# Making the output products of a slot's x and first activations in the edge layers, from stored rows

**Profiler page.** How to read it: one execution, slowest core, us unless ns; L and a number is a source line. 1 busy time by engine, 2 the same in 40 slices (tenths; PEclk the granted TensorE clock), 3 DMA queues, 4 the chain that set the end, 5 groups by cost and what they waited for, 6 DMA issues and landing times. The chain is left out here.

```text
span 2186.4 us, 45767 instructions
## 1 busy us (share of the span) xinstructions
PE 1849.5 (85%) x11647; PEld 1541.7 (71%) x11647; DVE 1505.6 (69%) x5481; ACT 1205.2 (55%) x2859; POOL 1576.4 (72%) x1586
## 2 busy tenths in 40 slices
PE   1999999999999999999576665777759988888874
PEld 1899999999999999999554443555546766666653
DVE  2477777777777777777667775999975656655653
ACT  0556556556556556556366664677754545555443
POOL 2777777777777777777477775777757677777755
PEclk9999999999999999999899998555559999999998
DMA  3555656656655655655467775555553222222200
GB/s 114 162 187 187 207 187 190 207 186 192 203 179 190 206 178 193 205 176 196 137 176 204 206 202 161 145 146 149 146 137 80 55 61 61 61 61 58 54 23 11
DMA packets 347747, 321.22 MB, mean 147 GB/s; under 512 B 79871, under 2 KB 259970, under 8 KB 347268
## 3 DMA queue, kind: packets, MB, share of 16 engines
q1 hardware_dynamic: 293684, 244.75, 34.6%
q0 software_dynamic: 50176, 74.55, 14.0%
q10 hardware_dynamic: 3808, 1.06, 0.2%
HBM read 138.65 MB, written 186.04 MB: 149 GB/s over the span
## 5 line engine op out<-in xcount | busy, mean ns | idle before, releaser
L1049 POOL DMA_INDIRECT gs_l<-y_table,src_row x392 | 394.5, 1006 | 152.9 <-issue 86.2
L1394 POOL DMA_INDIRECT out_dram<-fin_at,final_to x196 | 199.2, 1016 | 90.2 <-issue 51.8
L887 POOL DMA_INDIRECT gs<-in_x_dram,src_idx x196 | 189.7, 968 | 99.5 <-issue 58.8
L1062 PE MATMUL pt_l<-ident,gs_l 128*128 128x128 f32 x392 | 109.1, 371 | 176.1 <-DMA gs_l<-y_table,src_row 176.1
L1384 POOL DMA_INDIRECT gs_at<-x_table,src_row x196 | 198.6, 1013 | 76.9 <-issue 54.6
L907 POOL DMA_INDIRECT src_row<-row_of_node,src_word x196 | 197.7, 1009 | 59.7 <-issue 59.7
L898 POOL DMA_INDIRECT row_of_node<-slot_row,slot_to x196 | 194.6, 993 | 59.8 <-issue 59.5
L891 POOL DMA_INDIRECT gd<-in_x_dram,dst_idx x196 | 188.2, 960 | 59.7 <-issue 59.7
L1062 PEld LDWEIGHTS pt_l<-ident,gs_l 128*128 128x128 f32 x392 | 48.6, 171 | 250.3 <-issue 124.2
L616 PE MATMUL yb<-MG,r 128*128 128x128 f32 x1568 | 191.0, 275 | 0.0
L616 PEld LDWEIGHTS yb<-MG,r 128*128 128x128 f32 x1568 | 186.6, 192 | 2.5
(11 more groups left out here) (210 smaller groups left out, 5404.3 us busy)
## 6 DMA issues: line engine op xcount, KB each, us to landing
x_in<-in_x_dram SPq DMA_DIRECT2D x98, 256.0 KB
y_table<-y1s SPq DMA_DIRECT2D x98, 256.0 KB
y_table<-y2s SPq DMA_DIRECT2D x98, 256.0 KB
x_table<-x1s SPq DMA_DIRECT2D x98, 256.0 KB, 2.1
out_dram<-fins SPq DMA_DIRECT2D x98, 256.0 KB, 3.1
skip_in_l<-skip_rows SPq DMA_DIRECT2D x196, 128.0 KB
dst_wide<-dst_list SPq DMA_DIRECT2D x49, 256.5 KB
y_table<-rows_s SPq DMA_DIRECT2D x98, 128.0 KB
```

The costliest lines, as they stand in the source:

```text
L887: nc.gpsimd.indirect_dma_start(out=gs[h][:, j, :], out_offset=None, in_=a["x"], in_offset=bass.IndirectOffsetOnAxis(ap=m.src_idx[:, col:co ...
L1049: nc.gpsimd.indirect_dma_start(out=gs[q][:, j, :], out_offset=None, in_=src_table, in_offset=bass.IndirectOffsetOnAxis(ap=m.src_row[:, col ...
L1062: last = nc.tensor.transpose(pt[q % 2][:, j * P:(j + 1) * P], gs[q][:, j, :], m.ident[:, :])
L1394: nc.gpsimd.indirect_dma_start(out=out, in_=fin[q][:, j, :], in_offset=None, out_offset=bass.IndirectOffsetOnAxis(ap=m.final_to[:, col:col ...
```

**Old kernel.**

| | before |
|---|---|
| median of three runs | 2192.46 us (2186.35 to 2199.11) |
| profiled execution | 2188.06 us, span in the trace 2186.4 us |
| TensorE matmuls busy | 1849.5 us (85%) |
| GpSimd busy | 1576.4 us (72%) |
| VectorE busy | 1505.6 us (69%) |
| ScalarE busy | 1205.2 us (55%) |
| mean granted TensorE clock | 0.922 of full speed |

**Computes.**

```python
# edge_index = (src, dst); N = 50000, D = 128, E = 25000, all float32
xs, h = [x], x
for l in range(3):
    agg = segment_sum(h[src], dst, N)
    h = relu(((1 + eps[l]) * h + agg) @ W1[l] + b1[l]) @ W2[l] + b2[l]
    xs.append(h)
x = layernorm(x + concatenate(xs, -1) @ Wf + bf)
# attention: Q from x[src], K and V from x[dst], bias from edge_attr_64;
# softmax over the edges of one destination, 8 heads, then Wo
x = layernorm(x + attention(x, edge_attr_64, (src, dst)))
```

**Change tried.** In the first pass, the product of a slot's first activations with `MG1` is cut from 256 to 128 columns, and the product of its x with `W0f` is no longer made there. The pass stores the turned x (`xdT`) and the activations (`re`) of each unit in two new DRAM tensors, `slot_x` and `slot_r1`, in place of the rows in `skip_rows`. Layer 1 loads the activations (`own_in`) in place of `skip_rows` and multiplies them there by the right half of `MG1`, added in PSUM; one VectorE operation, the separate addition of `cf`, goes. Layer 2 loads x as well as `skip_rows` and multiplies it there by `W0f`. The stages of SyncE in the edge layers are written out in full, not as a loop. `settle` is one semaphore increment by the engine itself.

```diff
@@ first pass, SyncE: store(i)
-                    sp.dma_start(edge_rows(m.y1_table, edge + N), rows_s[h][:, :, 0:P]
+                    sp.dma_start(edge_rows(m.y1_table, edge + N), rows_s[h][:, :, :]
                                  ).then_inc(rows_stored[h], 16)
-                    sp.dma_start(edge_rows(m.skip_rows, edge), rows_s[h][:, :, P:2 * P]
-                                 ).then_inc(rows_stored[h], 16)
+                    sp.wait_ge(xdT_ready[h], i + 1)
+                    settle(sp, passed_sp)
+                    sp.dma_start(m.slot_x[:, bass.DynSlice(edge, ET)], xdT[h][:, :]).then_inc(xd_stored[h], 16)
+                    sp.wait_ge(re_ready[h], i + 1)
+                    settle(sp, passed_sp)
+                    sp.dma_start(m.slot_r1[:, bass.DynSlice(edge, ET)], re[h][:, :]).then_inc(re_stored[h], 16)
@@ first pass, TensorE: edge_rows_out(i, h)
-                pe.wait_ge(xdT_ready[h], i + 1)
                 reuse(pe, rows_out[1 - h], i + h)
                 for j in range(ER):
                     cut = slice(j * P, (j + 1) * P)
-                    nc.tensor.matmul(e2[:, j, :], re[h][:, cut], m.MG1[:, :], start=True, stop=True,
-                                     skip_group_check=True)
-                    last = nc.tensor.matmul(e2[:, j, P:2 * P], xdT[h][:, cut], m.W0f[:, :], start=False,
-                                            stop=True, skip_group_check=True)
+                    last = nc.tensor.matmul(e2[:, cut], re[h][:, cut], m.MG1[:, 0:P], start=True, stop=True)
@@ first pass, ScalarE: edge_turn_out, edge_relu, edge_out
-                reuse(act, rows_done[h], i)
+                reuse(act, xd_stored[h], 16 * i)
...
                 reuse(act, rows_done[h], i)
+                reuse(act, re_stored[h], 16 * i)
...
-                nc.scalar.activation(rows_s[h][:, :, :], e2[:, :, :], ACT.Copy).then_inc(rows_out[h], 1)
+                nc.scalar.activation(rows_s[h].rearrange("p j d -> p (j d)"), e2[:, 0:ET], ACT.Copy
+                                     ).then_inc(rows_out[h], 1)
@@ edge layers, SyncE
+            def load_own(n, q):
+                reuse(sp, rows_done, n - RING + 1)
+                sp.dma_start(own_in[q][:, :], (m.slot_x if final else m.slot_r1)[:, bass.DynSlice(n * ET, ET)]
+                             ).then_inc(own_loaded[q], 16)
...
-            pipeline(sp, UNITS, [(load_skip, -1), (store, 5 if final else 4)])
+            straight(UNITS, [(load_own, -1)] + [(load_skip, -1)] * final + [(store, 5 if final else 4)])
@@ edge layers, TensorE: products(n, q)
+                pe.wait_ge(own_loaded[q], 16 * use(n, q))
                 if final:
                     for j in range(ER):
-                        last = nc.tensor.matmul(pr[q % 2][:, j, 0:P], re[q][:, j * P:(j + 1) * P], m.G3[:, :],
-                                                start=True, stop=True)
+                        cut = slice(j * P, (j + 1) * P)
+                        nc.tensor.matmul(pr[q % 2][:, j, 0:P], own_in[q][:, cut], m.W0f[:, :],
+                                         start=True, stop=False)
+                        last = nc.tensor.matmul(pr[q % 2][:, j, 0:P], re[q][:, cut], m.G3[:, :],
+                                                start=False, stop=True)
...
                 for j in range(ER):
-                    last = nc.tensor.matmul(pr[q % 2][:, j, :], re[q][:, j * P:(j + 1) * P], m.MG2[:, :],
-                                            start=True, stop=True)
+                    cut = slice(j * P, (j + 1) * P)
+                    nc.tensor.matmul(pr[q % 2][:, j, :], re[q][:, cut], m.MG2[:, :], start=True, stop=True,
+                                     skip_group_check=True)
+                    last = nc.tensor.matmul(pr[q % 2][:, j, P:2 * P], own_in[q][:, cut], m.MG1[:, P:2 * P],
+                                            start=False, stop=True, skip_group_check=True)
@@ edge layers, VectorE: add_skip (not final)
-                nc.vector.tensor_tensor(s_out[q][:, :, :], pr[q % 2][:, :, P:2 * P], skip_in[q][:, :, :],
-                                        ALU.add).then_inc(part_ready, 1)
-            def add_constant(n, q):
-                dve.wait_ge(part_ready, n + 1)
-                nc.vector.tensor_tensor(s_out[q][:, :, :], s_out[q][:, :, :], m.cf[:, 0:ER, :], ALU.add
-                                        ).then_inc(sum_ready, 1)
+                nc.vector.tensor_tensor(s_out[q][:, :, :], pr[q % 2][:, :, P:2 * P], m.cf[:, 0:ER, :],
+                                        ALU.add).then_inc(sum_ready, 1)
```

More of the change, by code:

```diff
@@ L98, in lay_out @@
     m.skip_rows = nc.dram_tensor("skip_rows", (EP, D), F32).ap()
+    m.slot_x = nc.dram_tensor("slot_x", (P, EP), F32).ap()
+    m.slot_r1 = nc.dram_tensor("slot_r1", (P, EP), F32).ap()
     m.row_of_node = nc.dram_tensor("row_of_node", (N * WORDS, 1), I32).ap()
@@ L475, in nodes_and_first_layer @@
         re = sb2("re", [P, ET])
-        rows_s = sb2("rows_s", [P, ER, 2 * P])
+        rows_s = sb2("rows_s", [P, ER, P])
         chain = [ps(f"chain{h}", [P, NT]) for h in range(2)]
@@ L482, in nodes_and_first_layer @@
         e1 = ps("e1", [P, 2, ET])
-        e2 = ps("e2", [P, ER, 2 * P])
+        e2 = ps("e2", [P, 512])
         x_loaded = pair("x_loaded")
@@ L527, in nodes_and_first_layer @@
         rows_stored = pair("rows_stored")
+        xd_stored = pair("xd_stored")
+        re_stored = pair("re_stored")
+        passed_sp = sem("passed_sp")
         passed_dve = sem("passed_dve")
@@ L591, in _ @@
                     sp.wait_ge(s[h], 16 * STEPS)
-                sp.wait_ge(rows_stored[h], 32 * STEPS)
+                for s in (rows_stored, xd_stored, re_stored):
+                    sp.wait_ge(s[h], 16 * STEPS)
         @block.tensor
@@ L737, in edge_out @@
                 act.wait_ge(rows_done[h], i + 1)
-                reuse(act, rows_stored[h], 32 * i)
-                nc.scalar.activation(rows_s[h][:, :, :], e2[:, :, :], ACT.Copy).then_inc(rows_out[h], 1)
+                reuse(act, rows_stored[h], 16 * i)
+                nc.scalar.activation(rows_s[h].rearrange("p j d -> p (j d)"), e2[:, 0:ET], ACT.Copy
+                                     ).then_inc(rows_out[h], 1)
             def root(i, h, n):
@@ L983, in edge_layer @@
         re = ring("re", [P, ET])
+        own_in = ring("own_in", [P, ET])
         skip_in = ring("skip_in", [P, ER, P])
@@ L997, in edge_layer @@
         gathered = ring_of_sems("gathered")
+        own_loaded = ring_of_sems("own_loaded")
         skip_loaded = ring_of_sems("skip_loaded")
@@ L1009, in edge_layer @@
         sum_ready = sem("sum_ready")
-        part_ready = sem("part_ready")
         shift_ready = sem("shift_ready")
@@ L1153, in add_skip @@
                 dve.wait_ge(rows_done, n + 1)
-                dve.wait_ge(skip_loaded[q], 16 * use(n, q))
                 if final:
+                    dve.wait_ge(skip_loaded[q], 16 * use(n, q))
                     reuse(dve, x1_ready, n - RING + 1)
@@ L1206, in _ @@
             else:
-                pipeline(dve, UNITS, [(sums, 1), (add_skip, 3), (add_own, 1), (add_constant, 3)])
+                pipeline(dve, UNITS, [(sums, 1), (add_skip, 3), (add_own, 1)])
 def attention(nc, m, a, out):
```

**Forecast.** The prediction took GpSimd's indirect DMAs to bound the kernel, so TensorE's saving was slack; a few us gained where layers drain and a few lost to transfers summed near zero, giving 2189 us, between 2173 and 2210 us.

**Outcome.** The edit cost 0.55% of the run time.

The changed kernel takes 2204.89 us, the median of four runs (2201.47 to 2207.30), against 2189.91 us for four runs of the kernel before. The ratio on record is 1.0055, with a 95% interval of 1.0030 to 1.0079 (the quotient of these two medians is 1.0068): it is slower, by somewhat more than half a percent. The profiled execution took 2201.47 us, with a span of 2199.8 us.

A forecast was written before the change was run, and what follows sets the result against it.

The forecast's parts named there:

- GpSimd paces the kernel wherever the change acts: First pass and edge layers: GpSimd issues indirect DMAs back to back, one every 1.28 to 1.32 us, hardly waiting on TensorE.
- what the change takes from TensorE is slack: First pass: removing TensorE's x product, about 80 us, and halved columns of similar size gains no time.
- The saving: First pass, TensorE: x product about 80 us by busy time, the halved columns of a similar size.
- 784 DMAs at 1.28 us still need about 1,005 us.: First pass: no gather or scatter is removed, so GpSimd's indirect DMAs still need that long.
- Layer 1 fits the additional products: Layer 1: four more matmul records per unit, estimated 0.53 us; TensorE's 1.72 us becomes 2.25 of a unit's 2.55.
- Layer 2's clock rises and the addition fits: Layer 2: TensorE's clock rises from 0.57 under a load like layer 1's, which ran at 1.00; added matmuls fit.
- a layer 2 at half clock: Rival: layer 2's new records cost about 1.06 us against 0.70 idle per unit, some 35 us; slower by over 0.5%, 0.18.
- A few us back where the layers drain, a few lost to two extra transfers and their waits: Edge layers' drain against two extra transfers: a few us gained, a few lost, sum near zero.

**Why the prediction was wrong on the direction, though its range held.**

**The main cause.** The change freed TensorE in the first pass, and that made GpSimd's indirect DMAs longer. With TensorE's cut alone in the kernel before (and the copy of its result halved), the time rose by 0.44% on record (2195.37 against 2186.88 us in the medians); with the removed products put back into the changed kernel, results unused, the loss vanished (2188.14 us). The same 784 indirect DMAs of the first pass were busy 770.2 us before and 782.7 us after, and the span grew by 13.4 us. A DMA that begins while VectorE runs an instruction with both tensors in SBUF is lengthened by what is left of that instruction, less about 0.12 us: up to 1.47 us in place of 0.94 under the 512-element addition of `bo`. In the changed kernel the DMAs that began under the product-and-sum for `z` lost 5.9 us (0.3 before) and those under the comparison for `same` 3.6 us (0.8 before), and the addition cost 17.9 in place of 15.1 us. Replacing that one addition with a shorter one, of a scalar, brought the changed kernel to 2186.55 us, the time of the kernel before.

Before, TensorE's step bounded this loss. A step took 20.54 us, GpSimd's sixteen DMAs would have taken an estimated 20.0 to 20.3 us unhindered, and VectorE's instructions came round with TensorE's step. A DMA that begins earlier under an instruction is held longer, so GpSimd was pushed back to the same place in each step: in the last 24 steps its first gather began 13.3 us before the step's first `z`, to 0.1 us. In the changed kernel that distance wanders between 9.9 and 13.7 us, and the lengthening is no longer limited to what TensorE's step leaves over. That the holds are what keeps the place is read from the traces; no run sets it apart.

The Trainium skill, page "SBUF — State Buffer", section "Who interferes with whom", states that a VectorE instruction with two SBUF inputs contends with a GpSimd instruction that reads SBUF, and that one with at most one SBUF input outside its two-port modes does not. The traces agree on the addition with two SBUF operands, 17.9 us lost to 48 DMAs, and on the addition of the same size that reads one operand from PSUM, 0.4 us lost to 74. The addition of a scalar, with one tensor in SBUF, held 16 of 38 DMAs for the rest of its time; whether it ran in a two-port mode no run here shows. That it is the DMA's read of its index column that waits is argued from this, not measured by itself.

**"GpSimd paces the kernel wherever the change acts", and what the change takes from TensorE is slack.** Wrong for the kernel before in the first pass. GpSimd showed hardly a wait there, but TensorE was busy 480.0 of 480 us, and it was TensorE that set the step: the step is 20.54 us in both halves of the pass, though GpSimd's own work differs, and with the large addition of the kernel before made a scalar one the step stayed 20.54 us and the kernel took 2185.94 against 2186.88 us. What GpSimd had to spare, an estimated 0.25 us a step in the first half and 0.56 us in the second, showed as longer DMAs and not as a wait. So the work removed could gain very little; it was not slack in the sense of having no effect, because it kept VectorE's instructions, and with them the DMAs, at a fixed place. The saving was also smaller than reckoned: TensorE's busy time fell by 33.5 us in 480, an estimated 70 us in the pass against some 160. After the cut, TensorE waits for gathers instead. Waits of TensorE in the changed kernel, 70 to 1,040 us (total, times, longest); the first two were not there before:

```profile
PE e L657 <- DMA gd<-in_x_dram,dst_idx: 49.5, 27, 5.7
PE ob L644 <- DVE u L861: 6.7, 19, 0.4
PE chain L634 <- ACT y1s L725: 1.2, 1, 1.2
```

**"784 DMAs at 1.28 us still need about 1,005 us."** This is the step that failed. The prediction let GpSimd's DMAs set the length of the first pass, at 1.28 us each whatever the other engines do. That price is not fixed. It is an unhindered pitch of about 1.25 us (0.945 and a gap of 0.30; 1.29 for a write of the map) plus what VectorE adds, and the added part depends on where its instructions fall: the pass took 1009.5 us before and 1022.8 us after, 1.288 and 1.305 us for each DMA.

**Layer 1 fits the additional products:** that was right. TensorE went from 80.6 to 103.5 of 120 us there, and GpSimd issued 93 DMAs in place of 94.

**Layer 2's clock rises and the addition fits:** that was right too. The granted clock went from 0.57 to 1.00 with 531 in place of 360 matmul records in 120 us, and busy time fell from 88.2 to 72.5 us. The rival named, a layer 2 at half clock and 2226 us, did not come. That GpSimd paces layer 2 is not shown: VectorE is busy 113 of 120 us there in both kernels and, like GpSimd, shows no wait but issue gaps (4.4 us between 1,400 and 1,580 us before, 4.1 after).

**A few us back where the layers drain, a few lost to two extra transfers and their waits:** neither showed. Over both layers the gathers took 1.7 us more, and with the stores in place and TensorE's work restored, the ratio was 1.0008 (0.9998 to 1.0017).

**The range.** 2204.89 us lies between the 2173 and 2210 us given, but that was luck: the slower side stood for a layer 2 at half clock, and a longer first pass was not among the ways considered. A time slower by over 0.5%, to which the prediction gave 0.18, is what was measured.

**What to carry to other kernels.**

When two engines are full in the same stretch, as TensorE and GpSimd were here, removing work from one can gain at most the small difference to the other, and it also moves everything that was in step with it. An engine that shows no waits need not be the one that sets the pace, and need not have a fixed pitch: look at the spread of its instruction's durations (0.94 to 1.47 us here), and see what runs on VectorE when the long ones begin. Here a large addition with one operand in PSUM held no DMA, and a shorter addition took the loss away where GpSimd set the step; in the kernel before, where TensorE set it, the same edit gained nothing. Test a lost gain by putting the removed work back with its result unused; one run separates its effect from that of everything else in the change.

**What was not expected of the hardware.**

VectorE's hold on an indirect DMA of GpSimd shows in GpSimd's busy time and not as a wait: the gaps stayed at 0.30 us, about 59.7 us per 196 DMAs in every kernel, while the held ones grew to 1.47 us. The hold can keep GpSimd in step with another engine: in the kernel before it came to 0.25 us in each step of the first half of the pass and 0.56 us in each of the second, and with the large addition made a scalar one to the same two values, from other instructions. And raising TensorE's granted clock in layer 2 from 0.57 to 1.00 did not shorten that layer: 91 DMAs in 120 us before, 90 after.
